# Graph 1's rows of x loaded from ScalarE's queue, behind graph 0's

## The chip, the cores and the metric

One Trainium2 chip, 8 of its cores, each running the same program on its own four graphs. The metric is device microseconds of the slowest core. Times before: 116.51 us, the median of 3 runs (116.05 to 116.97). The profiled execution took 115.39 us by itself.

## What is computed

32 graphs of 256 nodes with 128 features share one 256x256 adjacency. Four residual layers follow one another, each on a layer norm with a ReLU:

```python
h = jnp.maximum(_layernorm(x, axis=-1), 0.0)
x = x + _L0_gnn_ref(h, adj, adj, L0_gnn_Theta1, L0_gnn_bias)      # Chebyshev hops x, A, A^2, one weight, ReLU
h = jnp.maximum(_layernorm(x, axis=-1), 0.0)
x = x + _L1_gnn_ref(h, adj, adj, ..., 5)                          # gated unit, 5 steps, each with a hop by A
h = jnp.maximum(_layernorm(x, axis=-1), 0.0)
x = x + _L2_gnn_ref(h, L2_gnn_a, adj, adj)                        # attention over nodes
h = jnp.maximum(_layernorm(x, axis=-1), 0.0)
x = x + _L3_gnn_ref(h, adj, adj, L3_gnn_weight_1)                 # hops by A, A^2, A^3 with weights
```

Each core does all four layers for its graphs 0 to 3. A core's input x is laid out as 128 partitions by graph by 256 (two node tiles of 128 features), so one graph is a 128 KB load of 128 rows of 1 KB. The other inputs are the same for every core: adjacency (two loads of 128 KB, one for each node tile), its transpose (256 KB), the first layer's weight `theta` (320 KB), its bias, the gates (512 KB), and the last layer's weight (448 KB).

## The kernel before

There are no loops over graphs. Every engine has a hand-written list of steps (the strings VECTOR, SCALAR, TENSOR and POOL), each step named with its graph and, in layer 1, its time step (`m_lo:2.0`). An engine works strictly through its list, and a step waits on semaphores for what it reads. So a step that waits holds up all that stands behind it on its engine.

The loads are issued from two engines. SyncE (SP, `sync`, L274 on) issues the two halves of the adjacency (L276), then graph 1's rows of x (L277), theta (L278), after a wait for a POOL memset the bias (L280), graphs 2 and 3 (L282), the gates, the gate biases, the attention vector, the transposed adjacency and the last weight (L283 to L287). ScalarE (ACT) issues graph 0's rows of x (L629) as its very first act, ahead of its table load and of its list. SP's issues go to one DMA queue of the core (q1 on the profile's page), ACT's to another (q10).

The start of the program, in its order, is what the change touches:

- PE turns the two halves of the adjacency as they land (`turn_adj`), ACT rounds them (`adj_hi`, L637) and the turned ones (`adj_t_hi`, L641), DVE takes the remainders (`adj_lo`, `adj_t_lo`, all on L409).
- DVE's list begins `adj_lo stats0:0 adj_t_lo:0.0 adj_t_lo:0.1 stats0:1 norm0:0 h0_lo:0 norm0:1 power0_lo:0.0 power0_lo:0.1 bias_lo stats0:2`. The steps `stats0:g` (L443) are the first readers of graph g's rows. `stats0:1` stands ahead of `norm0:0` (L458), although that needs only graph 0.
- POOL's list begins `pick var_eps0:0 rstd0:0 var_eps0:1 rstd0:1 cheb0 adj2_sum var_eps0:2 rstd0:2`. `var_eps` is L357, `rstd` L364, `cheb0` (L322 to L326) adds up theta, and `adj2_sum` (L379) adds the two parts of the squared adjacency once DVE's `power0_lo` is done.
- ACT's list: `adj_hi adj_t_hi adj_t_hi h0_hi:0 power0_hi power0_hi h0_turned:0 h0_hi:1 ...`, where `h0_hi:0` (L664) waits for `norm0:0`.

Of the kernel before, what the change touches and what calls it, by code (L numbers as in the profile page):

```python
# [149 lines left out]
def build(nc, x, adj, adj_t, theta, bias0, gates, gate_biases, att, weight3, out):  # L150

    with ExitStack() as whole:
# [3 lines left out]
        def each(name, cols=N, dt=F32):  # L156

            t = sb(name, [P, GRAPHS, cols], dt)
            return [t[:, g] for g in range(GRAPHS)]

        def sem(name):
            return whole.enter_context(nc.semaphore(name))
# [27 lines left out]
        x0, y0, h0_hi, h0_lo = each("x0"), each("y0"), each("h0_hi", dt=F32R), each("h0_lo", dt=F32R)  # L190
# [19 lines left out]
        x_landed, out_stored = ([sem(f"{n}{g}") for g in range(GRAPHS)] for n in ("x_landed", "out_stored"))  # L210
# [29 lines left out]


        (vector_turns, _), (scalar_turns, _), (pool_turns, _) = turns(VECTOR), turns(SCALAR), turns(POOL)
        tensor_turns, bank_of = turns(TENSOR)
        count = counts(vector_turns, scalar_turns, pool_turns, tensor_turns)

        def at(name, g=0, k=0):

            return count[name, g, k]
# [19 lines left out]
        def tiles(tile, t, width=P):  # L268

            return tile[:, t * width:(t + 1) * width]  # L270

        with nc.Block() as block:
            @block.sync
            def _(sp):  # L274
                for t in range(NT):
                    sp.dma_start(adj_nat[:, t, :], adj[:, t * N:(t + 1) * N]).then_inc(adj_landed[t], 16)  # L276
                sp.dma_start(x0[1], x[:, 1]).then_inc(x_landed[1], 16)  # L277
                sp.dma_start(theta_raw[:], theta).then_inc(theta_landed, 16)  # L278
                sp.wait_ge(bias_zero, 1)
                sp.dma_start(bias_rows[0:LOW + 1, :], bias0).then_inc(bias_landed, 16)  # L280
                for g in range(2, GRAPHS):
                    sp.dma_start(x0[g], x[:, g]).then_inc(x_landed[g], 16)  # L282
                sp.dma_start(gate_raw[:], gates).then_inc(gates_landed, 16)  # L283
                sp.dma_start(bias_raw[:], gate_biases).then_inc(gate_b_landed, 16)
                sp.dma_start(att_col[:], att).then_inc(att_landed, 16)
                sp.dma_start(adj_tr.rearrange("p t n -> p (t n)"), adj_t).then_inc(adj_t_landed, 16)
                sp.dma_start(weight3_raw[:], weight3).then_inc(weight3_landed, 16)  # L287

                for g, k in [(g, k) for name, g, k in vector_turns if name == "result"]:
                    sp.wait_ge(result_set, at("result", g, k))  # L290
                    if g == LAST:
                        sp.dma_start(out[g][:, k * P:(k + 1) * P], tiles(x3[g], k)).then_inc(out_stored[g], 16)
                    else:
                        sp.dma_start(out[g], x3[g]).then_inc(out_stored[g], 16)
                for g in range(GRAPHS):
                    sp.wait_ge(out_stored[g], NT * 16 if g == LAST else 16)
# [330 lines left out]
            @block.scalar  # L627
            def _(act):
                act.dma_start(x0[0], x[:, 0]).then_inc(x_landed[0], 16)  # L629
                def warm_up(g, k):  # L630

                    act.activation(warm[:], nc.const_aps.tensor(0.0, (P, NT), F32), ACT.Exp)
# [139 lines left out]
                def hop_c_step(g, k):  # L772
                    act.wait_ge(hop3_c_sum, at("hop3_c", g))
                    act.activation(hop_c[g], bank("hop3_c", g)[:, 0:N], ACT.Copy).then_inc(hop_c_set, 1)

                steps = {
                    "warm": warm_up, "adj_hi": adj_high, "adj_t_hi": adj_t_high, "bias_hi": bias_high, "gate_hi": gate_high,
                    "power0_hi": power0_high, "power1_hi": power_high_of(1, adj2_tr_hi),
                    "power2_hi": power_high_of(2, adj3_tr_hi[:]),
# [380 lines left out]
```

## Time and profile before

| | before |
|---|---|
| median of the runs | 116.51 us (116.05 to 116.97) |
| the profiled execution | 115.39 us |
| its span on the slowest core (core 0) | 113.6 us |
| spans of the 8 cores | 111.0 to 113.6 us |
| busy in the span: PE, DVE, ACT, POOL | 95%, 78%, 68%, 45% |
| chain that ended last | PE 66%, POOL 13%, issue 6%, DVE 5%, DMA 5% |
| granted clock of the cores | 0.997 to 1.000 |

The page is of the slowest core. TensorE is busy for nearly all of the span, and from about 25 us on almost without a gap; the first 25 us are the part in which it waits for other engines and for loads. The 5% of DMA in the chain is one piece at the very start, a load of x. The profiled execution is 1.12 us shorter than the median of the runs, and 1.79 us of it (115.39 less 113.6) lie outside the span.

### The profile page before, as it was taken

To read this page: it belongs to the slowest core of one execution; us is meant where nothing else is said; L and a number is where in the kernel's file an instruction comes from. 1 tells how busy PE (TensorE), PEld (TensorE's weight loads), DVE (VectorE), ACT (ScalarE), POOL (GpSimd) and SP (SyncE) were. 2 spreads that over 40 slices of the span, in tenths; PEclk is the share of its full clock that TensorE was granted. 3 is DMA by queue.
4 is the path that set the end of the run, shared out by engine and by line. 5 is a ranking of instruction groups with operands and counts; after the bars stand their busy time and mean duration, and the time that the engine had idled before them with its cause. 6 is when DMAs were issued, how large, how long until landed. Compare 5 with 4: busy or idle time off the path is not lost.

```text
span 113.6 us, 2553 instructions; the slowest of 8 cores (111.0 to 113.6 us)
## 1 busy us (share of the span) xinstructions
PE 107.6 (95%) x806; PEld 100.9 (89%) x806; DVE 88.9 (78%) x263; ACT 77.7 (68%) x214; POOL 50.8 (45%) x89
## 2 busy tenths in 40 slices
PE   7987999889999999999999999999999989999990
PEld 7886998679999999999999998989989989999990
DVE  0458879687779889898999989999988896875501
ACT  4506365568886697978787778797777897794430
POOL 6057678933513414135923673414589445221000
PEclk9999999999999999999999999999999999999999
DMA  2799100000000000000000000000000000100111
GB/s 86 106 300 307 44 6 0 0 0 0 6 6 0 3 0 0 0 6 0 0 0 0 6 3 0 0 6 0 3 0 0 0 0 9 46 0 0 46 52 46
DMA packets 2505, 3.09 MB, mean 27 GB/s; under 512 B 539, under 2 KB 1980, under 8 KB 2492
## 3 DMA queue, kind: packets, MB, share of 16 engines
q1 hardware_dynamic: 2348, 2.79, 8.6%
q10 hardware_dynamic: 144, 0.13, 0.4%
q8 instruction: 7, 0.11, 0.4%
q14 instruction: 6, 0.05, 0.1%
HBM read 2.40 MB, written 0.52 MB: 26 GB/s over the span
## 4 chain that ended last, share of the span: by engine, by line
PE 66%; POOL 13%; issue 6%; DVE 5%; DMA 5%; SPq 1%; ACT 0%; POOLq 0%
PE psum L810 11%; PE psum L828 8%; PE psum L829 8%; PE psum L833 8%; PE psum L1005 7%; PE psum L803 6%; PE psum L817 6%; PE psum L1092 6%; DMA x<-x 5%; POOL rstd L364 4%; DVE y L458 3%; POOL var_eps L357 2%; PE psum L1059 2%; POOL y L372 2%; PE psum L843 1%
## 5 line engine op out<-in xcount | busy, mean ns | idle before, releaser
L383 POOL TENSOR_TENSOR state_lo<-state,state_hi 128x256 fp32r<-128x256 f32 x20 | 16.4, 819 | 27.1 <-ACT state_hi L693 27.1
L828 PE MATMUL psum<-m_hi,gate_hi 128*128 128x256 f32 x60 | 19.1, 319 | 0.0
L364 POOL TENSOR_TENSOR rstd<-var_eps,minus_half 128x2 f32<-128x2 f32 x16 | 12.2, 764 | 13.2 <-DVE var_eps L451 12.6
L833 PE MATMUL psum<-m_lo,gate_hi 128*128 128x256 f32 x60 | 16.9, 285 | 0.0
L829 PE MATMUL psum<-m_hi,gate_lo 128*128 128x256 f32 x60 | 16.8, 280 | 0.0
L706 ACT ACTIVATE r_gate<-psum,gate_b 128x256 f32<-128x256 f32 x20 | 9.5, 476 | 3.8 <-PE psum L833 3.7
L1005 PE MATMUL psum<-rh,gate_u 128*128 128x256 f32 x40 | 12.0, 381 | 0.0
L828 PEld LDWEIGHTS psum<-m_hi,gate_hi 128*128 128x128 f32 x60 | 11.3, 189 | 0.5 <-ACT r_gate L706 0.2
L810 PE MATMUL psum<-both_tr_hi,ht_hi 128*128 128x256 f32 x40 | 11.6, 311 | 0.0
L829 PEld LDWEIGHTS psum<-m_hi,gate_lo 128*128 128x128 f32 x60 | 11.4, 190 | 0.1
L833 PEld LDWEIGHTS psum<-m_lo,gate_hi 128*128 128x128 f32 x60 | 11.2, 188 | 0.2 <-DVE m_lo L409 0.2
L498 DVE SCALAR_TENSOR_TENSOR kept<-z_gate,state 128x256 f32<-128x256 f32 x20 | 10.9, 543 | 0.3 <-ACT z_gate L710 0.2
L510 DVE SCALAR_TENSOR_TENSOR state<-kept,lifted 128x256 f32<-128x256 f32 x19 | 10.7, 561 | 0.4
L458 DVE TENSOR_SCALAR y<-x,moments_of,rstd 128x128 f32<-128x128 f32 x22 | 8.4, 425 | 2.8 <-POOL rstd L364 2.7
L701 ACT ACTIVATE m_hi<-psum 128x256 fp32r<-128x256 f32 x20 | 7.7, 384 | 4.2 <-PE psum L817 4.1
L714 ACT ACTIVATE cand<-psum,gate_b 128x256 f32<-128x256 f32 x20 | 9.5, 474 | 1.5 <-PE psum L1005 1.2
L810 PE MATMUL psum<-both_tr_lo,ht_hi 128*128 128x256 f32 x40 | 10.3, 279 | 0.0
L710 ACT ACTIVATE z_gate<-psum,gate_b 128x256 f32<-128x256 f32 x20 | 9.5, 474 | 1.1 <-PE psum L833 1.1
L504 DVE SCALAR_TENSOR_TENSOR lifted<-z_gate,cand 128x256 f32<-128x256 f32 x20 | 8.9, 444 | 0.7 <-ACT cand L714 0.6
L409 DVE TENSOR_TENSOR m_lo<-psum,m_hi 128x256 fp32r<-128x256 f32 x20 | 8.3, 417 | 1.2 <-ACT m_hi L701 1.1
L492 DVE SCALAR_TENSOR_TENSOR rh<-r_gate,state 128x256 f32<-128x256 f32 x20 | 8.4, 425 | 0.8 <-ACT r_gate L706 0.7
L693 ACT ACTIVATE state_hi<-state 128x256 fp32r<-128x256 f32 x20 | 8.2, 412 | 0.7 <-DVE state L510 0.5
(164 smaller groups left out, 317.4 us busy)
## 6 DMA issues: line engine op xcount, KB each, us to landing
gate_raw<-gates SPq DMA_DIRECT2D x1, 512.0 KB, 7.2
weight_raw<-weight SPq DMA_DIRECT2D x1, 448.0 KB, 6.7
x<-x SPq DMA_DIRECT2D x3, 128.0 KB, 6.1
out<-x SPq DMA_DIRECT2D x3, 128.0 KB, 1.7
theta_raw<-theta SPq DMA_DIRECT2D x1, 320.0 KB, 6.5
adj_nat<-adj SPq DMA_DIRECT2D x2, 128.0 KB, 3.2
adj_tr<-adj_t SPq DMA_DIRECT2D x1, 256.0 KB, 6.3
x<-x ACTq DMA_DIRECT2D x1, 128.0 KB, 3.3
```

Source lines behind the costliest of these rows:

```text
L364: pool.tensor_tensor(rstd[layer][g], var_eps[layer][g], minus_half[:], ALU.pow).then_inc(rstd_set[layer], 1)
L383: pool.tensor_tensor(state_lo[g], state[g], state_hi[g].bitcast(F32), ALU.subtract).then_inc(state_lo_set, 1)
L458: last = dve.tensor_scalar(tiles(out[g], t), tiles(source[g], t), moments_of[layer][g][:, 3 * t + 1:3 * t + 2], rstd[layer][g][:, t:t + 1] ...
L498: dve.scalar_tensor_tensor(kept[g], z_gate[g], 1.0, state[g], ALU.subtract, ALU.mult).then_inc(kept_set, 1)
L510: dve.scalar_tensor_tensor(state[g], kept[g], -0.5, lifted[g], ALU.mult, ALU.add).then_inc(state_set, 1)
L706: act.activation(r_gate[g], bank("u3", g, k)[:, 0:N], ACT.Tanh, bias=gate_b[:, 0:1], scale=0.5).then_inc(r_set, 1)
L710: act.activation(z_gate[g], bank("u3", g, k)[:, 0:N], ACT.Tanh, bias=gate_b[:, 1:2], scale=0.5).then_inc(z_set, 1)
L810: last = pe.matmul(out, tiles(v_hi, t), right[:, t, :], start=start, stop=False, skip_group_check=True)
L828: pe.matmul(out, gate_hi[:, which, :], v_hi, start=start, stop=False, skip_group_check=True)
L829: return pe.matmul(out, gate_lo[:, which, :], v_hi, start=False, stop=False, skip_group_check=True)
L833: return pe.matmul(out, gate_hi[:, which, :], v_lo, start=False, stop=False, skip_group_check=True)
L1005: pe.matmul(bank("w5", g, k)[:, 0:N], gate_u5[:], rh[g], start=False, stop=False, skip_group_check=True).then_inc(c_sum, 1)
```

## The change

Graph 1's load leaves SP's list and is issued by ACT, directly behind graph 0's and ahead of ACT's table load. Nothing else is edited: same bytes, same tiles, same semaphores, same step lists. Since a line goes away ahead of them, lines 278 to 629 of before are one lower in the changed kernel.

```diff
@@ -274,7 +274,6 @@
             def _(sp):
                 for t in range(NT):
                     sp.dma_start(adj_nat[:, t, :], adj[:, t * N:(t + 1) * N]).then_inc(adj_landed[t], 16)
-                sp.dma_start(x0[1], x[:, 1]).then_inc(x_landed[1], 16)
                 sp.dma_start(theta_raw[:], theta).then_inc(theta_landed, 16)
@@ -627,6 +626,7 @@
             def _(act):
                 act.dma_start(x0[0], x[:, 0]).then_inc(x_landed[0], 16)
+                act.dma_start(x0[1], x[:, 1]).then_inc(x_landed[1], 16)
                 def warm_up(g, k):
```

SP's issues from its start, before (`x0` is the tile of all graphs' rows; the first row of it is graph 1, the later x2 row graphs 2 and 3):

```order
L276 DMA adj_nat<-adj 128x256 x2
L277 DMA x0<-x 128x256
L278 DMA theta_raw<-theta 128x640
L280 DMA bias_rows<-bias0 33x256
L282 DMA x0<-x 128x256 x2
```

And in the changed kernel:

```order
L276 DMA adj_nat<-adj 128x256 x2
L277 DMA theta_raw<-theta 128x640
L279 DMA bias_rows<-bias0 33x256
L281 DMA x0<-x 128x256 x2
L282 DMA gate_raw<-gates 128x1024
```

Theta now stands directly behind the adjacency, and every later load of SP is one issue earlier.

ACT's first rows before (the ACTIVATE rows are the first steps of its list):

```order
L629 DMA x0<-x 128x256
L637 ACT_TABLE_LOAD
L637 ACTIVATE both_hi<-adj_nat 128x256 x2
L641 ACTIVATE both_tr_hi<-psum 128x256 x2
L664 ACTIVATE h0_hi<-y0 128x256
```

And in the changed kernel:

```order
L628 DMA x0<-x 128x256
L629 DMA x0<-x 128x256
L637 ACT_TABLE_LOAD
L637 ACTIVATE both_hi<-adj_nat 128x256 x2
L641 ACTIVATE both_tr_hi<-psum 128x256 x2
L664 ACTIVATE h0_hi<-y0 128x256
```

The second issue (graph 1) stands between graph 0's and the table load; the steps behind keep their order. The lists of PE, DVE and POOL are the same in both kernels.

## Rows read from the trace of the kernel before

**Rows 1.** Spans: core, us from first to last instruction, mean granted clock.

```profile
core 0: 113.6 us, clock 1.000
core 1: 112.5 us, clock 1.000
core 2: 111.8 us, clock 1.000
core 3: 112.9 us, clock 0.998
core 4: 111.2 us, clock 1.000
core 5: 113.1 us, clock 1.000
core 6: 111.0 us, clock 1.000
core 7: 112.4 us, clock 0.997
```

**Rows 2.** Chain that ended last, core 0, first 12 us: start us, us, what.

```profile
1.64 5.68 DMA x<-x
...
11.14 1.29 POOL adj L379
```

**Rows 3.** Timeline, core 0: start us, us, engine line op out<-in [idle before <-releaser].

```profile
0.73 0.41 ACTq L629 DMA_DIRECT2D x<-x  x1
...
2.10 0.43 SPq L278 DMA_DIRECT2D theta_raw<-theta  x1
...
4.51 0.42 ACT L637 ACTIVATE both_hi<-adj_nat 128x256 fp32r<-128x256 f32 x1 [0.17 <-DMA adj_nat<-adj]
...
5.64 0.74 DVE L409 TENSOR_TENSOR both_tr_lo<-psum,both_tr_hi 128x256 fp32r<-128x256 f32 x2
...
6.10 0.71 POOL L364 TENSOR_TENSOR rstd<-var_eps,minus_half 128x2 f32<-128x2 f32 x1
...
7.33 0.43 DVE L443 BATCH_NORM_STATS2 moments_of<-x 128x6 f32<-128x256 f32 x1 [0.95 <-DMA x<-x]
...
7.69 0.59 DVE L458 TENSOR_SCALAR y<-x,moments_of,rstd 128x128 f32<-128x128 f32 x2
```

**Rows 4.** Timeline, core 7, the same steps.

```profile
6.01 0.42 DVE L443 BATCH_NORM_STATS2 moments_of<-x 128x6 f32<-128x256 f32 x1
...
6.55 0.60 DVE L458 TENSOR_SCALAR y<-x,moments_of,rstd 128x128 f32<-128x128 f32 x2
...
10.01 1.28 POOL L379 TENSOR_TENSOR adj<-both_hi,both_lo 128x512 f32<-128x512 f32 x1 [0.44 <-DVE both_lo L409]
```

**Rows 5.** Chain of core 3 over its first 14 us.

```profile
1.63 6.52 DMA x<-x
```

**Rows 6.** Chain of core 5 over its first 14 us.

```profile
1.64 5.21 DMA x<-x
```

**Rows 7.** Stretches of core 0: us, busy by engine, PEclk, DMA share, GB/s.

```profile
2.50:3.00 0.50, 0.50 (x4) 0.50 (x4) 0.00 (x0) 0.00 (x0) 0.33 (x2) 1.00 0.94 311
4.00:4.50 0.50, 0.49 (x2) 0.18 (x1) 0.12 (x1) 0.34 (x1) 0.00 (x0) 1.00 0.11 6
4.50:5.00 0.50, 0.47 (x2) 0.47 (x3) 0.34 (x2) 0.42 (x1) 0.00 (x0) 1.00 0.29 97
```

**Rows 8.** DMA issues of the page: out<-in engine op xcount, KB each, us to landing.

```profile
x<-x ACTq DMA_DIRECT2D x1, 128.0 KB, 3.3
```

**Rows 9.** Timeline, core 4: ACT's first activation.

```profile
3.34 0.42 ACT L637 ACTIVATE both_hi<-adj_nat 128x256 fp32r<-128x256 f32 x1 [0.89 <-DMA adj_nat<-adj]
```

**Rows 10.** Timeline, core 3: theta's first reader, `adj2_sum`, and `var_eps1:1`.

```profile
10.48 0.75 POOL L322 TENSOR_TENSOR cheb<-theta_raw 128x256 f32<-128x256 f32 x1 [0.79 <-DMA theta_raw<-theta]
...
12.18 1.28 POOL L379 TENSOR_TENSOR adj<-both_hi,both_lo 128x512 f32<-128x512 f32 x1
...
20.08 0.29 POOL L357 TENSOR_SCALAR var_eps<-moments_of 128x2 f32<-128x2 f32 x1 [0.38 <-DVE moments_of L443]
```

**Rows 11.** Timeline, core 0: `var_eps1:1`.

```profile
19.84 1.23 POOL L357 TENSOR_SCALAR var_eps<-moments_of 128x2 f32<-128x2 f32 x1 [0.37 <-DVE moments_of L443]
```

## The prediction, made before the changed kernel had run

> **What bounds the kernel now.** I read the spans of all cores first, since the metric is the slowest of them [rows 1]: core 0 needs 113.6 us, core 6 only 111.0, with the clock of all at or near 1.0. So the same program loses 2.6 us somewhere on core 0. Second, the chain of core 0 [rows 2]: it begins with a load of x that is issued at 1.64 us and takes 5.68 us, to 7.32. That is graph 1's load, the one the change moves. Third, the timeline around its landing [rows 3]: DVE finishes `adj_t_lo` at 6.38 (5.64 + 0.74), sits idle for 0.95 us, and starts `stats0:1` at 7.33, released by DMA x. `norm0:0` follows at 7.69, though graph 0's `rstd0:0` had been ready since 6.81 (6.10 + 0.71). Graph 0 waits for graph 1's rows only because DVE works through its list in order.
>
> Does such a delay reach the end? Core 7 answers it [rows 4]. There `stats0:1` starts at 6.01 with no wait, `norm0:0` at 6.55, and `adj2_sum` at 10.01, which is 3.46 behind `norm0:0`; on core 0 it is 3.45 (11.14 less 7.69) [rows 2, 3]. From the start of `adj2_sum` to the end core 0 takes 102.46 us (113.6 less 11.14) and core 7 102.39 (112.4 less 10.01) [rows 1, 2, 4]. So between these two cores the delay of the start is carried one for one through the remaining 102 us. Cores 3 and 5 have the same piece in their chains, 6.52 and 5.21 us long, so graph 1 lands at 8.15 and 6.85 there [rows 5, 6].
>
> **The change, part by part.**
>
> *Issue on ACT.* One issue takes ACT 0.41 us, from 0.73 [rows 3]. The second starts at about 1.14, so graph 1's issue is 0.50 us earlier than 1.64 [rows 2]. The table load and ACT's list move back by 0.41 us. What hides this is ACT's idle time ahead of its first activation, which waits for the adjacency: the shortest that I found is 0.89 us, on core 4 [rows 9]. Cost: nothing. With that cover gone, it would be 0.41.
>
> *Landing of graph 1.* This trace has no second load on ACT's queue. Lower bound of the landing: graph 0 needs 3.3 us there [rows 8]; issued at 1.14 the same time gives 4.4. Upper bound: it takes as long as core 3's did, 6.52 [rows 5], which from 1.14 gives 7.7. In between lies core 0's own 5.68, giving 6.8. I take a landing at or below 6.3, nearer the lower end, because in the new place it stands behind one load of its queue instead of two, and the row it most resembles is that of the same queue, same size, same source.
>
> *What an early landing gives on core 0.* `stats0:1` then starts right behind `adj_t_lo`, at about 6.30, and ends at 6.73, before `rstd0:0` is ready at 6.81. `norm0:0` starts at 6.85 instead of 7.69: 0.84 us. Landing earlier still gives no more, since `rstd0:0` is then the bound. PE, ACT and POOL lists are untouched, and by the comparison with core 7 above the 0.84 goes through to the end.
>
> *Theta and the later loads of SP.* Each issue moves up by 0.46 us (2.10 less 1.64) [rows 2, 3]. Only core 3 shows that theta can bind: `cheb0` waits 0.79 us for it [rows 10]. This part can only help, by at most 0.46 us there; on core 0 I count it at nothing, as `cheb0` has no such wait. The bias wait on a memset is long over at its new time.
>
> *The second half of the adjacency.* It now shares the 16 DMA engines with graph 1's rows. On core 0 ACT waits 0.17 us for it, to 4.51 [rows 3], so any delay of it is passed on. Bounds: nothing, if graph 0's rows, which go ahead on the same queue, are moving until it is done; and 0.42 us, 128 KB at the 311 GB/s of the busiest stretch [rows 7]. I take 0 to 0.1 and leave it out of the sum.
>
> **The sum.** Core 0: 113.6 - 0.84 = 112.76 us. Core 1, at 112.5, does not have the wait in its way, and core 5 (113.1) needs only 0.34 of its later landing to fall below 112.76. So the slowest span is about 112.8, and the profiled execution 115.39 - 0.84 = 114.55 us. The median of the runs is 1.12 us above the profiled one. On that scale the forecast is 116.51 - 0.84 = **115.7 us**, 0.7% less. About 1% (1.17 us) is what a measurement of this kernel can tell from no change.
>
> **Rivals.**
>
> *B: only the issue slot is won, or a pause still catches the load.* Core 0's DMA engines moved 311 GB/s from 2.5 to 3.0 us, then 6 GB/s from 4.0 to 4.5 and 97 from 4.5 to 5.0 [rows 7]. Graph 1's rows fell into this pause; nothing in the rows says it belongs to SP's queue alone. If the pause is of the engines, the load issued at 1.14 keeps core 0's 5.68 us and lands at 6.82: a gain of 0.50 us, 116.0. If its end is fixed in time, the load still lands at 7.3, and the gain is 0: 116.5. Against it: on core 7 the load lands early enough even now, issued in the old place [rows 4]. The Trainium skill states this rival's rule ("DMA: Bandwidth & Descriptors", section "Issuing engines are not separate DMA queues"): loads from ScalarE and SyncE run on the same 16 DMA engines, and spreading them saves only the time of issuing. By that rule the gain here would be the 0.50 us of the earlier issue. No row of before shows whether it holds for a load that sits behind one neighbour instead of two.
>
> *C, the other side: the adjacency's second half falls into the pause.* Now it lands at about 4.5 on core 0, at the end of a stretch that already moves only 6 GB/s [rows 3, 7]. If graph 1's rows take turns with it by even 0.1 to 0.4 us on one DMA engine, its last rows may have to wait the pause out. It would then land between 5.0, where the traffic comes back [rows 7], and 7.32, where graph 1's rows landed [rows 2]: 0.5 to 2.8 us late; I take 1.5. The whole start waits for this load on every core, so against the 0.84 it decides from a delay of 0.84 on. At 1.5 core 0 ends 0.66 later: 117.2. Against it: on ACT's queue graph 0's 128 KB go first.
>
> *D: more than the forecast.* Core 3's landing at 8.15 was harmless to the metric by luck: `adj2_sum` started at 12.18, yet its span is only 112.9, 100.7 us later and not 102.4 [rows 1, 10]. Part of this is `var_eps1:1`, 0.29 us there and 1.23 on core 0 [rows 10, 11], at the same place in the list. With core 0's 102.46 us behind 12.18 its span would be 114.6, and the time 116.4, just the median of the runs. If the typical run is held by such a core, taking the wait away gives up to 116.4 - 114.55 = 1.9 us: 114.7. The step of 0.94 us in `var_eps1:1` stays in either kernel, and some of the eight cores will have it.
>
> *E: the change does nothing*, as transfers are hidden: excluded by the 0.95 us wait on core 0, save in the form of B.
>
> **How the numbers follow.** Forecast (0.5 to 1.1 gained): 0.38. B (0 to 0.5): 0.28. D: 0.20. C: 0.14. The forecast's own range is 115.4 to 116.0. The 8-in-10 range takes in D's end and the milder half of C: 114.7 to 117.0. Faster by over 1%: D and a tenth of the forecast case, 0.24 in all; slower by over 1%: only C with a delay of 2 us or more, 0.09; within 1%: 0.67.
>
> **What the changed profile would show.** Right: no wait for x in front of DVE's second L443, `norm0:0` at about 6.85 or earlier on every core; no load of x in the chains; the cores' spans closer, the slowest near 112.8 and still one with the long `var_eps1:1`. ACT's first activation at its old time. Wrong: a wait for DMA x in front of that L443 on one core or more (B); ACT's second `both_hi` much later than 4.51, released by DMA adj (C); `cheb0` waiting for theta on the slowest core.

## The result and the profile after the change

| | before | after |
|---|---|---|
| median of 14 runs each, us | 116.09 (114.97 to 117.64) | 117.69 (116.33 to 118.89) |
| ratio, 95% interval | | 1.0136 (1.0099 to 1.0173) |
| profiled execution, us | 115.39 | 117.34 |
| its span, us | 113.6 | 115.5 |
| mean span of its eight cores, us | 112.3 | 113.4 |

The change makes the kernel slower by 1.4%. The prediction was 115.7 us, 0.7% less than before, with 117.0 as the upper end: it is wrong in sign, and the time lies outside its range. With 14 executions the kernel before is at 116.09 us, not at the 116.51 of the three that the forecast started from. What the slowest core shows is rival C.

The spans of the cores, to be held against [rows 1]:

```profile
core 0: 115.5 us, clock 1.000
core 1: 114.1 us, clock 1.000
core 2: 113.0 us, clock 1.000
core 3: 111.6 us, clock 1.000
core 4: 114.2 us, clock 0.999
core 5: 112.2 us, clock 0.999
core 6: 112.6 us, clock 1.000
core 7: 114.3 us, clock 0.998
```

The chain of core 0 (start us, us, what), which answers to [rows 2]:

```profile
0.73 0.38 SPq L276
...
1.16 5.61 DMA adj_nat<-adj
...
6.82 0.90 PE psum L861 x3
7.72 2.56 PE psum L851 x12
```

No load of x is left in it. In its place stands the adjacency's second half, issued at 1.16 and landed at 6.77.

The timeline of core 0, which answers to [rows 3] (start us, us, engine, line, operation, idle before and its releaser):

```profile
0.77 3.32 PE L851 MATMUL psum<-const-float32-0.0 128*128 128x128 f32 x14 [0.77 <-PEq L1155]
...
1.16 0.46 ACTq L629 DMA_DIRECT2D x<-x  x1
...
1.63 0.42 SPq L277 DMA_DIRECT2D theta_raw<-theta  x1
1.65 1.28 ACT L637 ACT_TABLE_LOAD   x1 [1.65 <-PEq L1155]
...
3.76 0.42 ACT L637 ACTIVATE both_hi<-adj_nat 128x256 fp32r<-128x256 f32 x1 [0.83 <-DMA adj_nat<-adj]
...
3.88 0.44 PE L861 MATMUL psum<-ident,adj_nat 128*128 128x128 f32 x1
...
6.79 0.42 ACT L637 ACTIVATE both_hi<-adj_nat 128x256 fp32r<-128x256 f32 x1 [2.62 <-DMA adj_nat<-adj]
...
6.82 0.90 PE L861 MATMUL psum<-ident,adj_nat 128*128 128x128 f32 x3 [2.49 <-DMA adj_nat<-adj]
...
7.51 2.77 PE L851 MATMUL psum<-const-float32-0.0 128*128 128x128 f32 x12
...
8.58 0.42 DVE L442 BATCH_NORM_STATS2 moments_of<-x 128x6 f32<-128x256 f32 x1
...
9.12 0.60 DVE L457 TENSOR_SCALAR y<-x,moments_of,rstd 128x128 f32<-128x128 f32 x2
...
9.93 0.78 PE L870 MATMUL psum<-both_hi,both_tr_hi 128*128 128x256 f32 x2
10.04 0.73 POOL L321 TENSOR_TENSOR cheb<-theta_raw 128x256 f32<-128x256 f32 x1
...
13.45 1.29 POOL L378 TENSOR_TENSOR adj<-both_hi,both_lo 128x512 f32<-128x512 f32 x1 [1.70 <-DVE both_lo L408]
```

`stats0:1` at 8.58 waits for nothing: the 0.95 us of before are gone. But ACT's second `both_hi` starts at 6.79, 2.28 us later than 4.51, and `adj2_sum` (L378) is 2.31 us later than before.

Core 7 of the same execution, to be held against [rows 4]:

```profile
4.66 0.30 PE L861 MATMUL psum<-ident,adj_nat 128*128 128x128 f32 x1 [0.56 <-DMA adj_nat<-adj]
...
6.09 0.42 ACT L637 ACTIVATE both_hi<-adj_nat 128x256 fp32r<-128x256 f32 x1 [1.13 <-DMA adj_nat<-adj]
...
6.49 1.50 PE L851 MATMUL psum<-const-float32-0.0 128*128 128x128 f32 x12
...
7.75 0.48 PE L870 MATMUL psum<-both_hi,both_tr_hi 128*128 128x256 f32 x2
7.88 0.43 DVE L442 BATCH_NORM_STATS2 moments_of<-x 128x6 f32<-128x256 f32 x1
...
8.41 0.60 DVE L457 TENSOR_SCALAR y<-x,moments_of,rstd 128x128 f32<-128x128 f32 x2
```

Two things are to be seen in this pair. First, `stats0:1` stands 1.79 us behind the second `both_hi` on both cores, and on the other six as well: the whole start hangs on that load. Second, the same twelve warm-up matmuls (L851) take 2.77 us on core 0 and 1.50 on core 7, and the first two of L870 take 0.78 and 0.48. The pace of core 0 is that of the program's first matmuls: fourteen of L851 take 3.32 us on core 0 and on core 7 alike, 0.24 each, and 2.77 for twelve is 0.23 each. So core 0 was at the half pace before its wait, and the wait did not slow it down. Core 7 has the full pace from 4.66 us on (one L861 in 0.30 against 0.44); core 0 still takes 0.63 for the two of L879 at 10.93 (core 7: 0.40), and has the full pace from about 12.0. The clock column shows 1.00 for both, and the trace of core 0 holds no record of the clock. That the long wait put off the full pace is not shown: core 4 waits 1.68 us and takes 1.50 for the twelve, and core 5 of the second execution of this kernel (after_again, below) waits 0.79 us and takes 2.77.

The stretches of core 0 (us, busy by engine, PEclk, DMA share, GB/s), which answer to [rows 7]:

```profile
3.50:4.00 0.50, 0.50 (x4) 0.45 (x3) 0.00 (x0) 0.24 (x1) 0.00 (x0) 1.00 0.85 37
4.00:4.50 0.50, 0.32 (x2) 0.03 (x1) 0.29 (x1) 0.18 (x1) 0.00 (x0) 1.00 0.00 0
4.50:5.00 0.50, 0.00 (x0) 0.00 (x0) 0.14 (x1) 0.00 (x0) 0.00 (x0) 1.00 0.00 0
5.00:5.50 0.50, 0.00 (x0) 0.00 (x0) 0.00 (x0) 0.00 (x0) 0.00 (x0) 1.00 0.52 53
```

The pause of before is there again, at 4.0 to 5.0 us with nothing moved. Before, the adjacency's second half was in by 4.5 us; now its last rows come behind the pause. What the two queues had moved on core 0 from 1.5 to 4.5 us (queue: packets, MB, share of 16 engines; q10 is ACT's, q1 SP's). Before:

```profile
q1 hardware_dynamic: 297, 0.27, 53.1%
q10 hardware_dynamic: 144, 0.13, 15.0%
```

After:

```profile
q10 hardware_dynamic: 174, 0.16, 60.6%
q1 hardware_dynamic: 260, 0.24, 24.6%
```

The sum is nearly the same, 441 packets and 434. ACT's queue has 30 more of them, graph 1's rows, and SP's 37 fewer. Graph 0's 128 KB are 144 packets (q10 before), so the two halves of the adjacency need 288: before, SP's queue had passed that number (297), now it is at least 28 short (260). In the mean of the eight cores the sum is 540 packets before and 526 after, with 144 and 240 of them on ACT's queue. The page's medians of the times from issue to landing:

```profile
x<-x ACTq DMA_DIRECT2D x2, 128.0 KB, 4.7
adj_nat<-adj SPq DMA_DIRECT2D x2, 128.0 KB, 4.3
```

Each median is of two loads that differ. On core 0 graph 0's rows took 3.2 us and graph 1's 6.3, the first half of the adjacency 3.0 and the second 5.6. Before, graph 0's took 3.3 [rows 8] and the two halves 3.2 and 3.3. On this core the first load of each queue is not slower; the second ones are caught.

On the eight cores the second `both_hi` starts at 6.79, 6.43, 5.63, 4.17, 5.96, 4.84, 5.40 and 6.09 us. Before it was 4.51 at the latest and 4.16 in the mean (where a row holds both activations, its start and its time less 0.42). In what follows, "late" means later than 4.6: none of eight before, seven after, 5.66 in the mean. The one core that is not late, core 3, has the shortest span. From the start of `adj2_sum` to the end a core takes 101.4 to 102.5 us in both kernels (100.7 on core 3 before). In the mean of the eight cores `adj2_sum` starts 1.09 us later (11.57 against 10.48), and the mean span is 1.1 us longer.

A second cost shows in the granted clock of the cores. In the changed kernel's executions behind the ratio, 11 of 88 cores have a mean of 0.985 or less; in those of the kernel before that stand beside the experiments, 4 of 456. In x2_between (below) one such core can be read: behind 2.70 us of idle PE its clock is at 0.50, the 1.2 GHz level, from about 7.3 to 10.7 us, and twelve of the warm-up matmuls take 2.73 us. What this adds to the 1.4% was not measured by itself.

### The profile page after: what moved, and what is told of

The parts are those of the page before. It is cut to its first block, busy times and chain, and to the rows that moved or that the text cites. A ratio compares the mean times of both kernels' runs of the same rounds, so it can differ in the third digit from the quotient of the medians.

```text
span 115.5 us, 2553 instructions; the slowest of 8 cores (111.6 to 115.5 us)
## 1 busy us (share of the span) xinstructions
PE 108.8 (94%) x806; PEld 103.0 (89%) x806; DVE 88.8 (77%) x263; ACT 77.8 (67%) x214; POOL 49.0 (42%) x89
## 4 chain that ended last, share of the span: by engine, by line
PE 81%; POOL 6%; DMA 5%; issue 4%; DVE 2%; SPq 0%; POOLq 0%
PE psum L810 15%; PE psum L828 8%; PE psum L829 8%; PE psum L833 8%; PE psum L817 7%; PE psum L1005 7%; PE psum L803 7%; PE psum L1092 6%; DMA adj_nat<-adj 5%; PE psum L823 5%; PE psum L851 3%; POOL rstd L363 2%; PE psum L1059 2%; POOL y L371 2%; PE psum L843 1%
## 5 line engine op out<-in xcount | busy, mean ns | idle before, releaser
L457 DVE TENSOR_SCALAR y<-x,moments_of,rstd 128x128 f32<-128x128 f32 x22 | 7.6, 388 | 1.7 <-POOL rstd L363 1.4
```

## The experiments

All ratios are to the kernel before, on the same chip; a single execution has none. "Second half" is the start of ACT's second `both_hi` in the profiled execution: mean and latest of the eight cores, and how many are late. "adj2_sum" is its latest start on the eight cores, and the last column the time of that same execution.

| kernel | ratio, 95% | second half, us | late | adj2_sum, us | this execution, us |
|---|---|---|---|---|---|
| before, first trace | | 4.16, 4.51 | 0 | 12.18 | 115.39 |
| before, again | | 4.87, 5.59 | 4 | 11.80 | 115.53 |
| the changed kernel | 1.0136 (1.0099 to 1.0173) | 5.66, 6.79 | 7 | 13.45 | 117.34 |
| the changed kernel, again | 1.0135 (1.0064 to 1.0206) | 5.11, 6.80 | 6 | 13.80 | 117.71 |
| x2_between | 1.0115 (1.0042 to 1.0189) | 6.04, 6.84 | 8 | 12.74 | 116.56 |
| theta_up | | 4.58, 5.93 | 3 | 13.40 | 117.60 |
| theta_held | 1.0044 (0.9995 to 1.0092) | 5.43, 6.53 | 6 | 12.42 | 116.21 |
| loads_held | 1.0038 (0.9994 to 1.0082) | 5.30, 6.02 | 6 | 11.93 | 116.01 |
| x1_act_late | 1.0163 (1.0128 to 1.0198) | 5.01, 6.10 | 5 | 13.51 | 117.56 |
| x1_held | 0.9995 (0.9963 to 1.0028) | 4.08, 4.38 | 0 | 11.43 | 115.40 |
| halves_split | 1.0028 (0.9994 to 1.0062) | 3.92, 4.39 | 0 | 12.11 | 116.34 |
| halves_then_x | 0.9966 (0.9935 to 0.9997) | 4.07, 5.27 | 1 | 12.45 | 115.94 |
| norm_first | 1.0013 (0.9975 to 1.0050) | 5.14, 6.06 | 6 | 12.52 | 115.86 |
| loads_late | | 6.84, 8.11 | 8 | 14.72 | 118.21 |

The time of an execution is 103.2 to 104.2 us more than the latest `adj2_sum` in all fourteen, whatever held it up. In loads_late every load is issued 2.2 us later; less these, four cores are late.

The second half alone does not order the kernels: theta_held and loads_held have it about as late as the changed kernel and lose about a third as much. It also falls late with one load on ACT's queue: over the three executions with the loads of before (before twice, norm_first) it stands at 4.72 in the mean and 10 of 24 cores are late, over the two of the changed kernel at 5.38 and 13 of 16. By these the second load on ACT's queue puts it off by 0.7 us in the mean, not by the 1.50 of the first pair.

The edits are shown against the kernel named ahead of each. My theory, A in the expectations, was that graph 1's rows on ACT's queue push the adjacency's last rows into the pause. The rivals were that theta in SP's third place does it, and that the pause is itself made by the loads that SP issues later.

### Theta held back a little (theta_held)

Against the changed kernel:

```diff
                     sp.dma_start(adj_nat[:, t, :], adj[:, t * N:(t + 1) * N]).then_inc(adj_landed[t], 16)
+                sp.wait_ge(pick_zero, 1)
                 sp.dma_start(theta_raw[:], theta).then_inc(theta_landed, 16)
```

> The changed kernel, but SP issues theta and what follows at its old time (about 2.1 us, behind a POOL memset's semaphore) instead of 1.64. Theory A (graph 1's rows on ACT's queue take turns with the adjacency's second half, whose tail then falls into the pause of the DMA engines): nothing mends, ACT's second both_hi still starts near 5.7 us on the mean of the cores (4.2 before), time about 117.7. Theory B (the harm is that theta moved up by one issue): back to about 4.2 and 116.

Theta is issued at 2.07 us, its time of before. The second half is still late on six cores, so theta's earlier issue is not what makes it late. Yet the time that theory A expected, 117.7, did not come: the ratio falls from 1.0136 to 1.0044 (116.17 us), so the earlier issue of SP's third load has a price, at least beside a second load on ACT's queue. In the profiled executions 0.3 us of the difference at `adj2_sum` is in the second half (6.53 against 6.79 and 6.80) and 0.8 to 1.1 us behind it (5.89 us from one to the other against 6.66 and 7.00). I had counted it as something that "can only help".

### Theta moved up alone (theta_up)

Against the kernel before:

```diff
-                sp.dma_start(x0[1], x[:, 1]).then_inc(x_landed[1], 16)
                 sp.dma_start(theta_raw[:], theta).then_inc(theta_landed, 16)
+                sp.dma_start(x0[1], x[:, 1]).then_inc(x_landed[1], 16)
```

> The kernel before, with theta issued ahead of graph 1's rows on SP; only graph 0's rows on ACT. Theory A: ACT's second both_hi starts near 4.2 us as before, since ACT's queue holds one load only. Theory B: it starts a microsecond or more later, as in the changed kernel. In both, graph 1's rows land behind theta, at 7 to 9 us, and the time suffers from that alone.

117.6 us in one execution. Three cores are late, which executions of the kernel before have too (four in before_again), though not its first trace. The loss is graph 1's, which now stands behind theta's 320 KB. Timeline of core 1, DVE:

```profile
9.61 0.43 DVE L443 BATCH_NORM_STATS2 moments_of<-x 128x6 f32<-128x256 f32 x1 [3.50 <-DMA x<-x]
```

So a wait for graph 1 can cost as much as one for the adjacency, if it is long enough.

### SP's further loads held until the adjacency is in (loads_held)

Against the changed kernel:

```diff
                     sp.dma_start(adj_nat[:, t, :], adj[:, t * N:(t + 1) * N]).then_inc(adj_landed[t], 16)
+                sp.wait_ge(adj_landed[1], 16)
                 sp.dma_start(theta_raw[:], theta).then_inc(theta_landed, 16)
```

> The changed kernel, but SP issues theta and all later loads only once the adjacency's second half has landed. Theory C (the pause is made by the backlog of later loads on SP's queue): no pause, second both_hi at 4.4 us or earlier and graph 1 landed by 4.6 on every core; time 115 to 115.5 unless theta, 2.5 us later, becomes the bound at about 10 to 11 us, then 116 to 117. Theory A with a pause that comes at a fixed time whatever is queued: second both_hi still near 5.7 us on the mean, time 118 or more.

Only 512 KB are under way until the second half lands, and six cores are late all the same, with the pause in place. The stretch of core 5 in which its second half is awaited:

```profile
4.00:4.50 0.50, 0.00 (x0) 0.00 (x0) 0.00 (x0) 0.00 (x0) 0.00 (x0) 1.00 0.04 14
```

SP issues theta there only at 5.97. So later loads are not what makes the pause. The time is 116.08 us against 115.74: more than two thirds of the loss are gone, as with theta_held.

### The two halves on two queues (halves_split)

Against the kernel before:

```diff
-                for t in range(NT):
-                    sp.dma_start(adj_nat[:, t, :], adj[:, t * N:(t + 1) * N]).then_inc(adj_landed[t], 16)
+                sp.dma_start(adj_nat[:, 0, :], adj[:, 0:N]).then_inc(adj_landed[0], 16)
...
+                act.dma_start(adj_nat[:, 1, :], adj[:, N:2 * N]).then_inc(adj_landed[1], 16)
                 act.dma_start(x0[0], x[:, 0]).then_inc(x_landed[0], 16)
```

> Adjacency's second half first on ACT's queue and graph 0's rows second; SP: first half, graph 1's rows, theta and the rest as before. Same four loads on the same two queues as in the changed kernel, the critical ones at the head. Theory A: the halves land together at about 3.3 to 3.8 us, second both_hi at 3.9 or earlier on nearly every core, and the loads of x take the pause: 116 or a little less, as graph 0's rows are wanted at about 5 and graph 1's at 6.3. A rival by which two loads on ACT's queue are harmful in themselves (the issue of a second load, the later table load) expects 117 to 118.

No core is late (3.92 in the mean). The rows of x take the pause instead: on core 4 `stats0:0` waits 2.15 us for graph 0's, to 7.12. One of two loads in second place was spared by making the other late, and the ratio is 1.0028. This kernel has two loads on ACT's queue and SP's third issue at 1.64, as the changed kernel has, so neither costs the 1.4% where the adjacency stands at the head of both queues.

### Graph 1 on ACT, graph 2 in its old place (x2_between)

Against the kernel before:

```diff
-                sp.dma_start(x0[1], x[:, 1]).then_inc(x_landed[1], 16)
+                sp.dma_start(x0[2], x[:, 2]).then_inc(x_landed[2], 16)
...
-                for g in range(2, GRAPHS):
+                for g in range(3, GRAPHS):
...
                 act.dma_start(x0[0], x[:, 0]).then_inc(x_landed[0], 16)
+                act.dma_start(x0[1], x[:, 1]).then_inc(x_landed[1], 16)
```

> The kernel before with only the second load on ACT's queue added: graph 1's rows go to ACT, and graph 2's rows (same size, same 1 KB rows) take graph 1's old place between the adjacency and theta on SP, so that SP's stream of sizes and its issue times are those of before. Theory A (the second load of ACT's queue takes turns with the adjacency and pushes its tail into the pause): ACT's second both_hi starts at 5.2 us or later on the mean of the cores, 1% or more over the kernel before. Theory B (theta's earlier issue does the harm, the second load on ACT alone does little): second both_hi at 4.2 to 4.5, within 0.4%. If both halves of the change contribute: second both_hi late, but the time at 1.004, as with theta held back.

Theta and the later issues keep the places of before; what is new is a second load on ACT's queue. All eight cores are late, and the ratio is 1.0115, within the interval of the full change. Timeline of core 1, ACT:

```profile
6.84 0.42 ACT L638 ACTIVATE both_hi<-adj_nat 128x256 fp32r<-128x256 f32 x1 [3.00 <-DMA adj_nat<-adj]
```

This is the clearest run for rival C: the second load on ACT's queue brings the loss with theta in its old place, while SP's third issue stands at 1.64 as before. By theta_held it brings a third of it where that issue comes at 2.07.

### The changed kernel again (after_again)

The file is unchanged.

> The changed kernel itself, as an anchor on the same chip for its variants. If the difference between it (1.0136) and the variant with theta held back (1.0044) is real, it comes out at 1.010 or more here; if it was the chip or chance, at 1.003 to 1.008.

1.0135: the same loss. Six cores are late, the last of them at 6.80, and this is again the slowest core, at 115.9 us.

### Graph 0's normalization ahead of graph 1's statistics (norm_first)

Against the kernel before:

```diff
-    adj_lo stats0:0 adj_t_lo:0.0 adj_t_lo:0.1 stats0:1 norm0:0 h0_lo:0 norm0:1 power0_lo:0.0 power0_lo:0.1 bias_lo
+    adj_lo stats0:0 adj_t_lo:0.0 adj_t_lo:0.1 norm0:0 stats0:1 h0_lo:0 norm0:1 power0_lo:0.0 power0_lo:0.1 bias_lo
```

> The kernel before with its loads as they were; DVE's list has norm0:0 ahead of stats0:1, so graph 0's normalisation no longer waits for graph 1's rows. It tests the step of the prediction that this wait costs what it lasts. If the delay of norm0:0 (0.84 us on core 0) goes through to the end, cores whose graph 1 lands late gain 0.5 to 1 us: ratio 0.992 to 0.996. If norm0:1 and the remainder of the squared adjacency, which still need graph 1's rows, then become the wait, no change, 0.998 to 1.002.

This was meant to take the wait for graph 1 off the path without touching a load. It gains nothing (1.0013), for two reasons. The new order has waits of its own: `adj2_sum` stands 6.46 us or more behind the second `both_hi` on every core, where it is about 5.8 without a wait in the old order. Timeline of core 1, DVE:

```profile
6.31 0.60 DVE L458 TENSOR_SCALAR y<-x,moments_of,rstd 128x128 f32<-128x128 f32 x2 [0.46 <-POOL rstd L364]
...
8.42 1.35 DVE L458 TENSOR_SCALAR y<-x,moments_of,rstd 128x128 f32<-128x128 f32 x2 [0.60 <-POOL rstd L364]
```

And the second half is late on six cores here, with the loads of the kernel before. The trace that the prediction read, with none late, was a favourable one.

### All loads about two microseconds later (loads_late)

Against the kernel before:

```diff
             def _(sp):
+                sp.wait_ge(pick_pair_set, 1)
...
             def _(act):
+                act.wait_ge(pick_pair_set, 1)
```

> The kernel before with all its loads held back to about 2.9 us (2.2 us later) on both queues. The DMA engines of the kernel before are nearly still from about 4.0 to 4.8 us. If the pause belongs to the moment since the launch, the loads' own data (now from about 3.9 us) is hit at once, or runs through without a pause if that is over by then. If it belongs to the loads themselves, about 2 us behind their first packets, it stands at about 6.0 to 7.0 us now. Time about 118.5 in both.

The first issues are at 2.92 us instead of 0.73. Stretches of core 0:

```profile
4.50:5.00 0.50, 0.00 (x0) 0.00 (x0) 0.00 (x0) 0.14 (x1) 0.00 (x0) 1.00 0.98 330
...
6.50:7.00 0.50, 0.50 (x7) 0.50 (x5) 0.39 (x2) 0.50 (x3) 0.00 (x0) 1.00 0.24 17
7.00:7.50 0.50, 0.50 (x5) 0.50 (x4) 0.50 (x3) 0.21 (x1) 0.03 (x1) 0.61 0.15 14
```

On this core the pause has moved from 4.0 to 6.5 us, by about as much as the issues. By this one execution it belongs to the loads and not to the launch. (It costs 118.21 us, as everything starts later.)

### Both halves first, then both rows of x on SP (halves_then_x)

Against the kernel before:

```diff
-                for t in range(NT):
-                    sp.dma_start(adj_nat[:, t, :], adj[:, t * N:(t + 1) * N]).then_inc(adj_landed[t], 16)
+                sp.dma_start(adj_nat[:, 0, :], adj[:, 0:N]).then_inc(adj_landed[0], 16)
+                sp.dma_start(x0[0], x[:, 0]).then_inc(x_landed[0], 16)
                 sp.dma_start(x0[1], x[:, 1]).then_inc(x_landed[1], 16)
...
-                act.dma_start(x0[0], x[:, 0]).then_inc(x_landed[0], 16)
+                act.dma_start(adj_nat[:, 1, :], adj[:, N:2 * N]).then_inc(adj_landed[1], 16)
```

> A candidate: the adjacency's second half is ACT's only load; SP issues the first half, graph 0's rows, graph 1's rows, theta and the rest. Theory A (what is in line behind or beside the halves matters only where it shares their time; the pause then takes whatever comes after): both halves land by 3.9 us on every core, graph 0's rows by 4.5 on most, graph 1's in or behind the pause as before. Time 115.2 to 115.6, ratio 0.993 to 0.998. If graph 0's rows, one place further back on SP, are caught by the pause as often as the second half was, no gain: ratio 1.00.

0.9966 (0.9935 to 0.9997), 115.37 us against 115.86: this is 0.3% faster than the kernel before, at the edge of the interval. Both halves are at the head of a queue, ACT's queue holds nothing else, and one core is late. The slowest core still waits for graph 1; chain of core 7:

```profile
1.64 7.00 DMA x<-x
```

### Graph 1 on ACT, but issued later (x1_act_late)

Against the changed kernel:

```diff
                 act.dma_start(x0[0], x[:, 0]).then_inc(x_landed[0], 16)
+                act.wait_ge(pick_zero, 1)
                 act.dma_start(x0[1], x[:, 1]).then_inc(x_landed[1], 16)
```

> The changed kernel with ACT's second issue (graph 1's rows) held back by about 0.9 us, to 2.1 us, ahead of the table load; SP as in the changed kernel, theta at 1.64. Theory A: graph 1's packets now come mostly behind the adjacency's second half, so that lands as in the kernel before; harm gone or most of it, ratio 1.000 to 1.005. A rival, by which the total of loads under way or theta's earlier place does it whatever the order: ratio 1.010 or more as in the changed kernel.

The largest loss that has a ratio, 1.0163, where theory A expected 1.005 at most. Five cores are still late. On core 0 ACT's queue had moved 144 packets by 4.5 us, as many as graph 0 has, and the second half was late all the same, at 5.70. So it can be late without graph 1's rows taking turns with it. What holds the slowest core is another load: graph 1, now issued behind theta, is waited for on every core. Timeline of core 5, DVE:

```profile
9.71 0.43 DVE L442 BATCH_NORM_STATS2 moments_of<-x 128x6 f32<-128x256 f32 x1 [3.50 <-DMA x<-x]
```

### Graph 1 on SP, held until the adjacency is in (x1_held)

Against the kernel before:

```diff
+                sp.wait_ge(adj_landed[1], 16)
                 sp.dma_start(x0[1], x[:, 1]).then_inc(x_landed[1], 16)
```

> The kernel before with SP holding graph 1's rows and all later loads until the adjacency's second half has landed; so only three loads (384 KB) are under way at the start. If the second half's landing depends on what shares its time, it lands at 4.5 us or earlier on all eight cores. If the pause hits at its own time about 2 us behind the first packets whatever is under way, some cores have it late here too. Graph 1 lands near 6.5 to 8, theta near 8 to 9.5; ratio 1.005 to 1.015 from these.

With only the adjacency and graph 0's rows under way no core is late. Timeline of core 6, first ACT, then DVE:

```profile
3.83 0.87 ACT L638 ACTIVATE both_hi<-adj_nat 128x256 fp32r<-128x256 f32 x2 [1.38 <-DMA adj_nat<-adj]
```

```profile
7.63 0.43 DVE L444 BATCH_NORM_STATS2 moments_of<-x 128x6 f32<-128x256 f32 x1 [1.48 <-DMA x<-x]
```

All eight cores now wait for graph 1, 0.22 to 1.48 us, and still the ratio is 0.9995, below the 1.005 to 1.015 expected. What the early adjacency gives, the late rows take back.

### The kernel before again (before_again)

The file is unchanged.

> The kernel before once more, for a second trace of it. Its first trace had ACT's second both_hi at 4.5 us or earlier on all eight cores; the variant with the same loads and another DVE order had it late (4.8 to 6.1) on six of eight. If the first trace was a lucky one, two to six cores are late here, and that, not graph 1's rows, sets the slowest core; if it was typical, at most one.

Four of eight cores are late, one of them core 6, the slowest at 113.8 us. Timeline of core 6, ACT:

```profile
5.59 0.42 ACT L637 ACTIVATE both_hi<-adj_nat 128x256 fp32r<-128x256 f32 x1 [0.65 <-DMA adj_nat<-adj]
```

## Why the prediction was wrong

**The step that failed** is the last term of the sum: "The adjacency's second half. ... I take 0 to 0.1 and leave it out of the sum." On core 0 it measured 2.28 us, and 1.50 in the mean of the eight cores (0.7 where both executions of the changed kernel are held against the three with the loads of before). Its upper bound, 0.42, was also too low. It priced the shared bandwidth (128 KB at 311 GB/s) and not what lies behind it, although rival C, a page further down, named the pause. A load that is pushed over the edge of a pause pays the pause, not its share of bandwidth. The argument that graph 0's rows go ahead on ACT's queue did not protect the half: on core 0 30 packets of graph 1 had moved by 4.5 us while at least 28 of the adjacency had not.

**The sum on core 0, redone.** The second `both_hi` is 2.28 later (6.79 less 4.51). The wait for graph 1 is gone: before, `adj2_sum` stood 6.63 behind the second `both_hi` (11.14 less 4.51) [rows 2, 3], and 5.79 on core 7, whose second `both_hi` was at 4.22. That is 0.84, the size forecast. PE at the half pace of the start until about 12.0 us puts 0.87 on, a term that the prediction did not have: `adj2_sum` starts at 13.45, 6.66 behind 6.79 instead of 5.79. (On cores 1, 2 and 4 to 7 of this execution it stands 5.77 to 5.79 behind.) 2.28 - 0.84 + 0.87 = 2.31, and `adj2_sum` is 2.31 later (13.45 less 11.14). From there to the end core 0 takes 102.05 us, against 102.46 before. So the span is 1.9 us longer.

**The carry to the end** was right, with the sign turned: a delay of the start does go through the remaining 102 us, as the mean of the eight cores shows (1.09 us later at `adj2_sum`, 1.1 us longer spans).

**Landing of graph 1.** I took 6.3 or earlier. The last of its packets came in at 7.47 us on core 0, within my bounds (4.4 to 7.7) but near the upper one; on five of the eight cores it was 6.1 or earlier. "The row it most resembles is that of the same queue" chose the wrong neighbour for core 0. It did no harm, since DVE reached `stats0:1` only at 8.58. The wait vanished on all eight cores as forecast, but on the seven late ones DVE itself came later, 6.63 us or more.

**The table load hidden** by ACT's wait: right. But "ACT's first activation at its old time" did not hold on cores 1, 6 and 7 (5.75, 4.41 and 4.54 us against 3.87, 3.51 and 3.36): there the first half is late too. The activation still waits for the adjacency on every core; the shortest wait left is 0.40 us, on core 3:

```profile
3.33 0.42 ACT L637 ACTIVATE both_hi<-adj_nat 128x256 fp32r<-128x256 f32 x1 [0.40 <-DMA adj_nat<-adj]
```

**Theta.** `cheb0` waits for nothing on core 0, as forecast. "Only core 3 shows that theta can bind" misread the trace of before: `cheb0` waits for theta on cores 2, 6 and 7 too (0.48, 0.78 and 0.32 us). And "can only help" was wrong: theta_held is the changed kernel with theta at its old time, and its ratio is 1.0044 instead of 1.0136. By which way the earlier issue costs is not settled, since the second half is late on six cores there, against seven and six in the changed kernel.

**The base.** The sum rested on one execution in which no core had a late second half. Two more with the same loads had four and six. So the slowest core of a typical execution of before was not held by graph 1's landing alone, and even a perfect removal of that wait (x1's wait gone, adjacency unharmed) could have given less than 0.84. Rival D looked for the 1.12 us between the profiled execution and the median in graph 1's landing; in before_again the slowest core waits for the adjacency instead. With 14 executions the distance is 0.70 us (116.09 less 115.39).

**Rival B.** The Trainium skill ("DMA: Bandwidth & Descriptors", section "Issuing engines are not separate DMA queues") says that loads of different engines interleave on the same DMA engines, and that a second issuer saves only the issuing time. The first half of it is what the packets of the two queues show here (174 and 260 by 4.5 us, 434 in all, against 441). By the second half the gain would have been 0.50 us; the runs show a loss of 1.4%. The same page ("Queues, rings and completion order") says that each DMA engine takes turns between its queues, packet by packet. The trace agrees in so far as the 30 packets more on one queue stand against 37 fewer on the other. What the rule makes of a second issuer depends on what its load takes turns with: here it was the load that everything waited for.

**What stays open.** What sets off the pause: not the later loads of SP (loads_held), and by one execution not the launch (loads_late). Up to 384 KB under way (x1_held) land ahead of it on all cores. Why the half is late on some cores without a second load on ACT's queue. When PE comes to its full pace. And why the changed kernel loses three times as much with theta at 1.63 us as at 2.07. The changed kernel and x2_between have five loads issued by 1.65 us, the kernel before, theta_held and loads_held four. The number of loads under way may matter beside their order; halves_split, with five and a ratio of 1.0028, speaks against the number alone. No run separates the two further.

## What to carry to other kernels

A load moved to a second queue does not only start earlier: it takes turns with the load at the head of the other queue, so ask first which load the start waits for, and give it the head of a queue with nothing behind it that could go ahead of its last packets (halves_then_x). Before an edit is costed at bandwidth, look in the stretches for a pause close behind the landing of the load that it touches; the price is then up to the pause. And where the metric is the slowest of eight cores, read the same row on all cores in more than one execution before calling one core's wait the bound.

## What the runs showed of the hardware that I had not expected

- A pause of the DMA engines close behind the first loads. On core 0 the two stretches from 4.0 us move 6 and 97 GB/s before and nothing after, and in loads_late the two from 6.5 move 17 and 14. Its depth and its time differ from core to core.
- Which loads fall behind it differs from execution to execution with the same program: the second half was late on 0 and 4 of 8 cores in two profiled executions of the kernel before.
- Matmuls at half pace from the start of the program: fourteen of L851 in 3.3 us on the cores of both kernels, while the clock column shows 1.00. The full pace (twelve in 1.50 us) comes at a different moment on each core, at 4.66 us or before it on core 7 of the changed kernel and at about 12.0 on core 0.
- `var_eps1:1` on POOL took 1.23 us on four cores of before and on two of after (cores 4 and 7), and about 0.29 on the others. It goes with no core and with neither kernel.
